# Groups of four tiles in runs of eight columns, two banks for the early transposes, new order lists, and inner steps by kind of product

## What was changed

- Tiles 4 to 15 come in groups of four instead of pairs. A tile's rows alternate in runs of R = 8, so a view of one tile takes 8 adjacent words and skips 24. `load_block` loads half a group (2 MB) in four transfers with rows of 512 bytes; `turn(t, part)` turns half a tile.
- `s_high`, `s_low`, `column_high` and `column_low` read those runs and write each weight tile into 128 adjacent words (`sorted_pieces`, `half_pieces`, `half_place`); TensorE's weights are plain slices (`weights`, `half_weights`). A half that has the natural tiles 0 to 3 in it takes two instructions of 512 elements, one that has not takes one of 1024 in the steps and two of 512 in the column phase.
- The early transposes use banks 6 and 7 in turn (tile 0: banks 0 to 3). Steps 0 to 2 work on banks 0 to 5 only (`early_step`); their products for banks 6 and 7 follow after the last transposes (`late_banks`). KH, KL and `bank7_first_segment` go.
- SH and SL have four buffers for the first eight steps, then two. Z has four and then three slots, and x is loaded into the slot of ZL, so that a load of x waits for the step that last used the slot.
- The segments have 4, 8, 8, 8 and 4 steps (before 4, 8, 10, 8, 2). Strips of tiles 8 to 11 stay until their last use; `load_again` and `sum_again` go. Tiles 8 and 12 have their Z made twice (before: 8 to 11).
- All four order lists are rewritten.
- A step that neither opens nor closes a segment takes its eight high products first, then the eight with ZL, then the eight with SL. The others go bank by bank as before.

The diff, cut to its core (the order lists in excerpts):

```diff
-    SEGMENTS = [(0, [0, 1, 2, 3]), (1, [0, 1, 2, 3, 4, 5, 6, 7]), (0, [4, 5, 6, 7, 8, 9, 10, 11, 12, 13]),
-                (1, [12, 13, 8, 9, 10, 11, 14, 15]), (0, [14, 15])]
+    EARLY = 3
+    LATE_BANKS = (6, 7)
+    GROUPS = range(NATURAL, NB, 4)
+    SEGMENTS = [(0, [0, 1, 2, 3]), (1, [0, 1, 2, 3, 4, 5, 6, 7]), (0, [4, 5, 6, 7, 8, 9, 10, 11]),
+                (1, [9, 10, 11, 8, 12, 13, 14, 15]), (0, [13, 14, 15, 12])]
     STEPS = [(t, half) for half, tiles in SEGMENTS for t in tiles]
...
+    LAST_USE = [max(s for s in range(S_END) if STEPS[s][0] == t) for t in range(NB)]
+    STRIP_SLOT = [2, 3, 0, 1] * 3 + [3, 0, 1, 2]
+    S_SLOT = [s % 4 if s < HB else s % 2 for s in range(S_END)]
+    Z_TILES = [0, 1, 2, 3, 4, 5, 6, 7, 8, 9, 10, 11, 8, 12, 13, 14, 15, 12]
+    Z_OF_STEP = [0, 1, 2, 3, 0, 1, 2, 3, 4, 5, 6, 7, 4, 5, 6, 7, 8, 9, 10, 11, 9, 10, 11, 12, 13, 14, 15, 16,
+                 14, 15, 16, 17]
...
+        slot_at = pair_at + [uh_at, uh_at + 2 * HALF * 4]
+        SH = [at(f"SH{i}", [HALF], F32R, a) for i, a in enumerate(slot_at)]
+        SL = [at(f"SL{i}", [HALF], F32R, a + HALF * 4) for i, a in enumerate(slot_at)]
...
+        z_at = [at_at + 12 * STRIP + i * 2 * ROW for i in range(4)] + [late_z_at + i * 2 * ROW for i in range(3)]
+        ZH = [at(f"ZH{i}", [D], F32R, a) for i, a in enumerate(z_at)]
+        ZL = [at(f"ZL{i}", [D], F32R, a + ROW) for i, a in enumerate(z_at)]
+        XZ = [at(f"XZ{i}", [D], F32, a + ROW) for i, a in enumerate(z_at)]
...
+        def turned_rows(t, c0=0, c1=N):
+
+            area = AT[:, group_of(t) * N:(group_of(t) + 4) * N]
+            return area.rearrange("p (y k i) -> p k y i", k=4, i=R)[:, t % 4, c0 // R:c1 // R, :]
+
...
+        def sorted_pieces(s, buf):
+
+            v = s_half(s)
+            if STEPS[s][1] == 0:
+                lo, hi = slice(0, HALF // 2), slice(HALF // 2, HALF)
+                return [(v[:, lo], buf[:, lo]),
+                        (v[:, hi].rearrange("p (x k i) -> p x k i", k=4, i=R),
+                         buf[:, hi].rearrange("p (k x i) -> p x k i", k=4, i=R))]
+            return [(v.rearrange("p (x k i) -> p x k i", k=4, i=R), buf.rearrange("p (k x i) -> p x k i", k=4, i=R))]
...
+        def weights(buf, half, b):
+
+            n = b if half == 0 else b % 4 * 2 + b // 4
+            return buf[:, n * P:(n + 1) * P]
+
+        def z_slot(k):
+            return k % 4 if k < HB else 4 + (k - HB) % 3
+
...
+        def turning_bank(t, n):
+
+            return banks[n] if t == 0 else banks[LATE_BANKS[n % 2]]
...
+            def load_block(first, part):
+                rows = slice(part * HALF, (part + 1) * HALF)
+                for q in range(4):
+                    c0 = first * P + P * q
+                    dst = AT[Q * q:Q * (q + 1), first * N:(first + 4) * N].rearrange(
+                        "p (b e) -> p b e", e=P)[:, part * HALF // Q:(part + 1) * HALF // Q, :]
+                    src = adj[rows, c0:c0 + P].rearrange("(b r) c -> r b c", r=Q)
+                    sp.dma_start(dst, src).then_inc(block_in[first, part], 16)
...
             def load_strip(t):
...
+                slot = STRIP_SLOT[t]
+                before = [j for j in range(t) if STRIP_SLOT[j] == slot]
+                if before:
+                    sp.wait_ge(sl_done, LAST_USE[before[-1]] + 1)
+                sp.dma_start(strip[slot][:, :], own_rows(adj, t)).then_inc(strip_in[slot], 16)
...
             def load_x(k):
...
+                t, slot = Z_TILES[k], z_slot(k)
+                if z_before(k) is not None:
+                    sp.wait_ge(prod_done, step_end(z_before(k)))
+                sp.dma_start(XZ[slot][:, :], own_rows(x, t)).then_inc(xz_in[slot], 16)
...
-            sp.wait_ge(prod_done, step_end(SEG_START[1]))
-            sp.wait_ge(zl_done, EARLY_X)
-            load_pair(8)
+            sp.wait_ge(tr_copied, CHUNKS * NATURAL)
+            load_block(8, 0)
+            load_block(8, 1)
+            load_x(8)
             load_strip(8)
-            load_x(8)
+            load_x(9)
             load_strip(9)
-            load_x(9)
-            load_pair(10)
+            load_x(10)
             load_strip(10)
             load_strip(11)
-            load_x(10)
-            load_pair(12)
+            sp.wait_ge(prod_done, step_end(Z_LAST[7]))
+            load_block(12, 0)
             load_x(11)
+            load_block(12, 1)
+            load_x(12)
             load_strip(12)
+            load_x(13)
             load_strip(13)
-            load_x(12)
-            sp.wait_ge(prod_done, step_end(Z_LAST[7]))
-            load_pair(14, range(0, 2))
-            load_x(13)
-            load_pair(14, range(2, 4))
+            load_x(14)
             load_strip(14)
+            load_x(15)
             load_strip(15)
-            for j in range(4):
-                load_again(j)
-                load_x(14 + j)
-            load_x(18)
-            load_x(19)
+            load_x(16)
+            load_x(17)
 
...
             def s_high(s):
                 t, half = STEPS[s]
...
+                if s_before(s) is not None:
+                    act.wait_ge(prod_done, step_end(s_before(s)))
+                act.wait_ge(sum_done, t + 1)
+                if half == t // HB:
+                    act.wait_ge(diag_done, t + 1)
+                for src, dst in sorted_pieces(s, SH[S_SLOT[s]]):
+                    ins = nc.scalar.activation(dst, src, ACT.Copy)
+                ins.then_inc(sh_done, 1)
 
...
+            save_part(0, 0)
+            save_part(0, 1)
+            save_part(0, 2)
+            save_part(0, 3)
+            save_part(0, 4)
+            save_part(0, 5)
+            save_part(0, 6)
+            s_high(7)
+            save_part(0, 7)
             degree_root(4)
...
+            s_high(15)
             degree_root(8)
-            s_high(15)
-            degree_root(9)
             z_high(8)
             s_high(16)
+            degree_root(9)
             z_high(9)
             s_high(17)
             degree_root(10)
             z_high(10)
             s_high(18)
             degree_root(11)
+            s_high(19)
             z_high(11)
-            s_high(19)
-            degree_root(12)
-            z_high(12)
...
+            def turn(t, part):
+
+                dve.wait_ge(block_in[group_of(t), part], 64)
+                v = turned_rows(t, part * HALF, (part + 1) * HALF)
+                nc.vector.transpose(v, v).then_inc(turned[t], 1)
...
+            s_low(19)
+            turn(12, 0)
+            turn(13, 0)
             z_low(11)
-            turn(12)
-            s_low(19)
+            turn(14, 0)
+            add_part(2, 0)
+            s_low(20)
+            add_part(2, 1)
+            turn(15, 0)
+            add_part(2, 2)
+            add_part(2, 3)
+            add_part(2, 4)
+            s_low(21)
+            add_part(2, 5)
+            add_part(2, 6)
+            turn(12, 1)
+            add_part(2, 7)
+            turn(13, 1)
+            turn(14, 1)
+            s_low(22)
+            turn(15, 1)
...
             def transpose_batch(t, n):
                 b = CHUNKS * t + n
                 pe.wait_ge(colpiece_in[n] if t == 0 else col_in[t], 16)
...
+                if t >= 1 and (t > 1 or n >= 2):
+                    pe.wait_ge(tr_copied, b - 1)
                 for i in range(4):
-                    last = nc.tensor.transpose(bank[:, i * P:(i + 1) * P], col[t][:, n * 4 + i, :], ident[:, :])
+                    last = nc.tensor.transpose(turning_bank(t, n)[:, i * P:(i + 1) * P], col[t][:, n * 4 + i, :],
+                                               ident[:, :])
...
+            def early_step(s, kinds, group=range(6)):
+
+                slot, zs = S_SLOT[s], z_slot(Z_OF_STEP[s])
+                for kind in kinds:
...
+                    w = SL[slot] if kind == "s low" else SH[slot]
+                    z = ZL[zs] if kind == "z low" else ZH[zs]
...
+                        ins = nc.tensor.matmul(banks[b][:, :], w[:, b * P:(b + 1) * P], z[:, :],
+                                               start=s == 0 and kind == "high", stop=False)
+                        if kind == "s low":
+                            ins.then_inc(prod_done, 1)
+
+            def late_banks(s):
+
+                slot, zs = S_SLOT[s], z_slot(Z_OF_STEP[s])
+                for b in LATE_BANKS:
+                    wh, wl = SH[slot][:, b * P:(b + 1) * P], SL[slot][:, b * P:(b + 1) * P]
+                    nc.tensor.matmul(banks[b][:, :], wh, ZH[zs][:, :], start=s == 0, stop=False)
+                    nc.tensor.matmul(banks[b][:, :], wh, ZL[zs][:, :], start=False, stop=False)
+                    nc.tensor.matmul(banks[b][:, :], wl, ZH[zs][:, :], start=False, stop=False).then_inc(prod_done, 1)
+
+            def step(s):
...
+                if EARLY < s and not first and not stop:
+                    for b in range(8):
+                        nc.tensor.matmul(banks[b][:, :], weights(SH[slot], half, b), ZH[zs][:, :],
```

(92 more changed lines are left out.)

490 lines of the change are left out of this document (214 added, 276 removed).

## The computation

```python
adj = adjacent_mat((A + A.T) * 0.5)   # A is adj, 2048 x 2048
#   adjacent_mat: a = a + eye; deg = sum(a, axis=1)
#                 dinv = where(deg > 0, deg ** -0.5, 0); dinv[:, None] * a * dinv[None, :]
y = Coefficient2 @ adj                # Coefficient2 is adj again
y = y @ x                             # x is 2048 x 512
out = layernorm(x + y)                # over the last axis, eps 1e-5
```

## Where the time went without the edit

| | |
|---|---|
| median of 3 runs | 419.74 us (418.32 to 422.92) |
| the profiled execution, device time | 421.51 us |
| its span | 419.4 us |
| PE, DVE, ACT, POOL busy | 91%, 58%, 28%, 6% of the span |
| mean granted clock of TensorE | 0.973 |
| moved by DMA | 49.54 MB |

### Its profile

The page is one execution under the profiler, slowest core; times in us unless marked ns, Lnnn a source line. Parts: engine busy times, 40 slices in busy tenths (PEclk is TensorE's granted clock), DMA queues, the critical chain, the costliest instruction groups (busy, mean ns, idle before and its releaser), DMA issues.

```text
span 419.4 us, 4227 instructions
## 1 busy us (share of the span) xinstructions
PE 381.2 (91%) x1600; PEld 308.8 (74%) x1600; DVE 244.6 (58%) x435; ACT 118.4 (28%) x186; POOL 23.6 (6%) x59
## 2 busy tenths in 40 slices
PE   3696699998999878998799999999999999999993
PEld 2575488776887756886588788888888888888882
DVE  1643638775739496679539952663444555555454
ACT  3443431315332112121326432222222112222210
POOL 0011101111031111002200000000000000000000
PEclk9998699999999988999899999999999999999999
DMA  7999139992799999430100000130111111111102
GB/s 233 337 346 186 52 107 245 315 184 72 213 218 279 272 243 308 152 100 25 52 26 0 2 0 2 50 101 2 50 50 52 50 50 52 50 51 51 34 31 86
DMA packets 68659, 49.54 MB, mean 118 GB/s; under 512 B 50848, under 2 KB 59040, under 8 KB 66720
## 3 DMA queue, kind: packets, MB, share of 16 engines
q1 hardware_dynamic: 68640, 49.29, 46.5%
HBM read 45.09 MB, written 4.19 MB: 118 GB/s over the span
## 4 chain that ended last, share of the span: by engine, by line
PE 64%; DVE 17%; DMA 6%; ACT 5%; issue 4%; SPq 3%; POOL 0%; ACTq 0%; DVEq 0%
PE bank L897 14%; PE bank L899 14%; PE bank L898 14%; PE bank L846 7%; PE bank L849 7%; PE bank L843 6%; DVE strip L539 5%; DVE SL L588 3%; DVE AT L536 3%; DMA col<-in_adj 2%; ACT SH L391 2%; DMA AT<-in_adj 2%; SPq L250 2%; DMA xr<-in_x 2%; PE bank L805 2%
## 5 line engine op out<-in xcount | busy, mean ns | idle before, releaser
L897 PE MATMUL bank<-UH,ATH 128*128 128x512 f32 x256 | 100.8, 394 | 0.4 <-DVE ATL L738 0.4
L899 PE MATMUL bank<-UH,ATL 128*128 128x512 f32 x256 | 100.7, 393 | 0.0
L898 PE MATMUL bank<-UL,ATH 128*128 128x512 f32 x256 | 100.5, 393 | 0.0
L738 DVE TENSOR_TENSOR ATL<-AT,ATH 128x512 fp32r<-128x512 f32 (+1 forms) x48 | 40.3, 867 | 77.2 <-ACT ATH L432 77.2
L432 ACT ACTIVATE ATH<-AT 128x512 fp32r<-128x512 f32 (+1 forms) x48 | 35.4, 768 | 84.1 <-PE bank L899 84.1
L897 PEld LDWEIGHTS bank<-UH,ATH 128*128 128x128 f32 x256 | 49.1, 192 | 11.0 <-DVE ATL L738 0.8
L588 DVE TENSOR_TENSOR SL<-strip,SH 128x1024 fp32r<-128x1024 f32 (+1 forms) x32 | 38.5, 1203 | 31.6 <-ACT SH L391 31.2
L849 PE MATMUL bank<-ZHr,SL 128*128 128x512 f32 x128 | 52.8, 413 | 4.4 <-DVE SL L588 4.4
L899 PEld LDWEIGHTS bank<-UH,ATL 128*128 128x128 f32 x256 | 49.1, 192 | 10.4
L898 PEld LDWEIGHTS bank<-UL,ATH 128*128 128x128 f32 x256 | 49.1, 192 | 10.2
L843 PE MATMUL bank<-ZHs,SH 128*128 128x512 f32 x117 | 48.2, 412 | 7.7 <-ACT ZHs L405 7.5
(11 more groups left out here) (66 smaller groups left out, 281.4 us busy)
## 6 DMA issues: line engine op xcount, KB each, us to landing
strip<-in_adj SPq DMA_DIRECT2D x15, 1024.0 KB, 8.1
AT<-in_adj SPq DMA_DIRECT2D x24, 512.0 KB, 9.2
xr<-in_x SPq DMA_DIRECT2D x32, 256.0 KB, 2.9
out<-outr SPq DMA_DIRECT2D x16, 256.0 KB, 2.0
col<-in_adj SPq DMA_DIRECT2D x3, 1024.0 KB, 10.0
strip<-in_adj SPq DMA_DIRECT2D x4, 512.0 KB, 9.3
col<-in_adj SPq DMA_DIRECT2D x4, 256.0 KB, 5.0
strip<-in_adj SPq DMA_DIRECT2D x4, 256.0 KB, 5.3
```

The lines of the kernel that those rows point to most:

```text
L738: ins = nc.vector.tensor_tensor(half_place(ATL[i % 2], lo, hi, groups), src, half_place(ATH[i % 2], lo, hi, groups).bitcast(F32), ALU.subt ...
L897: nc.tensor.matmul(bank[:, :], wh, UH[:, k, :], start=opens and n == 0, stop=False)
L898: nc.tensor.matmul(bank[:, :], wh, UL[:, k, :], start=False, stop=False)
L899: last = nc.tensor.matmul(bank[:, :], wl, UH[:, k, :], start=False, stop=ends)
```

## On the chip

The kernel now needs 7.5% less time.

The changed kernel takes 391.86 us (median of four runs, 387.75 to 397.9) against 421.33 us beside it: ratio 0.9246 [0.9144, 0.9348]. The profiled execution took 394.97 us, with a span of 392.9 us. The forecast of 383.5 us was 8.4 us too low; 391.86 lies within the range of 379 to 398.

What follows compares the result with a forecast made beforehand. TensorE was taken as the bound, with idle time, slow-clock stretches and product spacing to win: stage one -9.5, stage two -22.7, column phase -4.2, together -36.3 from the 419.4 us span, giving 383.5 us off the median; range 379 to 398.

Steps and rivals of the forecast that it cites:

- part 1: Stage one, steps 0 to 3: reordered transposes and 18 left-over products as filling cut it from 57.46 to 48.0 us.
- part 2: Stage two, steps 4 to 31: product order by kind, half turns and new lists leave 1.0 us of waits.
- The 0.6 us at add_part(2, 7): Stage two, step 20: add_part(2, 7), behind turn(12, 1), comes 0.6 us after the step gets to bank 7.
- the slack of 1.8 and 3.6 us: In 20 of 28 inner steps ZL is needed after 8 products (1.8 us), SL after 16 (3.6 us).
- part 3: Loads on SP's queue: strips land 5.1 us after issue if nothing is ahead; block 8 is whole at 82 to 93 us.
- Nothing is added: Transfers of strips, x and blocks: they cost the forecast time 0 us.
- my signs of being wrong: Half turns or s_high a third longer, SH or ZL waits around steps 8, 16, 19, 24, or sum 3 after 38 us.
- part 4: Stages two and three: adjacent weights space all 1440 products 0.2275 us apart; runs of 8 words cost DVE and ACT nothing.
- the rival that leaves it out: Stages two and three: packing weights gains nothing, spacing having another cause; 6.4 us lost, 390 us, chance 0.06.
- the first rival: Stage two: waits move instead of going, half of 19.6 us may stay; 394 us, chance 0.20.
- its second form: Stage two, waits that stay as late strips: at 12.1 us landing, each of seven could cost up to 3 us.
- changing the bank with every product: Inner steps: cycling banks holds the clock at its lower level, +96 us, 480 us; chance 0.03.

Runs made afterwards that it cites:

- the second (161.31): The changed kernel unaltered, timed again against the kernel before as a yardstick: 393.09 us, ratio 0.9271.
- R = 4: Changed kernel with R from 8 to 4, so a strip is 32 runs of 4 rows, 128 KB apart: 386.72 us, ratio 0.9202 to the kernel before.
- R = 1: Changed kernel with R from 8 to 1, so a strip is 128 single rows and views take every fourth word: 435.81 us, ratio 1.0375 to the kernel before.

## Afterwards

### Why the prediction was right, and where it was not

**The start** (part 1) was right: 48.10 us in the first profile and 48.16 to 50.37 in the six others of the table with the new start, against 48.0. Sum 3 starts at 35.38 us (34.7 forecast), and step 3 follows the left-over products at once (42.66 us).

**Inner steps** (part 2): the size was right, the reason wrong. Once the strips are fast, the waits of stage two are 1.4 us (0.8 for SH, 0.6 for `part`) where I took 1.0, and stage two is 154.72 us where I took 153.9. The 0.6 us at add_part(2, 7) are there to the tenth, and DVE is busy for 115.28 us (about 120). But I put the gain down to the slack of 1.8 and 3.6 us from the order by kind, and that order is worth nothing measurable in either kernel. What removes the waits is what remains of the change in this stage: new lists, half turns, four buffers of SH, no second sums. These were not taken apart. The trace of before shows the kind of place: at 145.79 us DVE has idled 5.71 us for a ZH that waits for its x load, then runs a whole turn of 2.31 us, and SL comes 2.44 us late. With the new lists the turns there are 1.24 us pieces between other work.

**Transfers** (part 3) is the step that failed, and it put the term at nothing: "Nothing is added" is short by some 10 us in the first profile (164.09 - 153.9) and about 7 in the second (161.31). I took a strip's 5.1 us alone on the queue from strips whose rows lie at even distances; the new ones are 16 runs of 8 rows, and 1 MB with its x load takes 5.7 us, longer than a step. I had asked what an 8-word run costs DVE and ACT, and had not asked what 8-row runs cost the queue. Then I held block 8 against the wrong instruction: turn(8, 1) at 93 us, while turn(8, 0) stands ahead of s_low(12); and x for z_high(11), which the list puts behind half of block 12, got no price (a wait for ZH at step 19 stood among my signs of being wrong, and it came). Blocks were too cheap as well: 12 to 23 us for all of block 8 came from the slices of 346 and 186 GB/s, and it took 30.9 us from issue to landing, and still 24.0 with R = 4. Both orders hold with faster strips, as R = 4 shows: no product waits for either.

**Spacing** (part 4) was right in kind: products stand 0.2267 us apart (0.2275 forecast), turns take 1.22, sums 2.29, s_high 1.05 us; the runs of 8 words cost nothing. The column phase with its tail gained 4.65 us (4.2). Alone in the kernel before it brings 4.0 us where the rival that leaves it out gave it 6.4. In its profile column phase and tail give 3.5 of that; that PE's waits in stage two (12.7 us there, 12.3 before) eat up the rest is likely, but not shown. The choice that "every second word" is the nearest row for runs of 8 turned out well, but R = 1 shows how near the other end was: with every fourth word the same rows would have misled me by a factor of 1.5 to 2.

**Rivals.** The time, 391.86 us, lies nearer to the first rival's 394 than to the forecast; by the ratio (0.9246; the forecast stands for 0.914, the rival for 0.939) it lies about half way. What came is close to its second form, late strips, but by another way. I named that at a landing of 12.1 us each strip could cost up to 3 us, and the median landing was 12.0; yet late strips themselves cost PE 0.8 us in all, and the blocks and the x load queued behind them 6. That the time still fell within the range is owed to its upper end, which holds two thirds of that rival's price and nothing for this way. The chance of 0.20 was too small for a transfer pattern that no row showed. The clock did not fall from changing the bank with every product: with R = 4, PE is granted 1.00 in the mean of stage two (the number ahead of the last two):

```profile
49.21:203.93 154.72, 153.29 (x674) 125.82 (x672) 115.67 (x174) 49.01 (x83) 38.95 (x48) 1.00 0.64 164
```

### What to carry to other kernels

A transfer's rate belongs to its pattern of rows as much as to its bytes: when a change regroups tiles, price the new pattern as an operation that the trace does not show, and compare its time with the period in which it is wanted (here 5.7 against 5.44 us). Slack given to the consumer moves a wait from one operand to another when the tile itself is late; look at what the late producer stands behind before counting on the order of products. And of a size that is free in the code, such as R, try the neighbours: 8, 4 and 1 gave 392, 387 and 436 us.

### What the runs showed of the hardware

- 1 MB in 16 runs of 8 rows into 128 partitions (with x loads in runs of 8 rows) moves at 228 to 239 GB/s, at distances of 72, 192, 200 and 256 KB alike; while the DMA engines are busy, 32 runs of 4 rows move at 338 and adjacent rows at 350 GB/s. A row of 8 KB keeps its engine for 0.58 to 0.61 us in the form of 16 runs and for 0.31 in the others.
- Reading every fourth word costs DVE 1.5 times in a sum and 1.7 times in a turn and ACT 2 times in a copy; every second word, or runs of 4 or 8 words, cost nothing. TensorE's weights do pay for every second word: products stand 0.2333 us apart instead of 0.2267.
- Blocks issued in pieces of 64 KB move 86 GB/s, one piece in 0.76 us, with the DMA engines busy for 0.29 of the time.
